# Row places loaded for three units at a time, a fifth one-hot moved to VectorE, an ELU by groups and a 16-bit count in a four-layer graph network

## The chip, the cores and the metric

The kernel runs on one core of one Trainium2 chip. The metric is the time of one execution on the device, in microseconds, median of three runs; less is better.

## The reference, cut to what matters

Four graph layers follow one another on 6250 nodes with 128 features and 100000 edges sorted by `dst`. Each layer normalises the nodes, takes a maximum with zero and adds its result to `x`. The change touches layers 0, 1 and 2:

```python
# layer 0: local mean of the neighbours (segment sum over dst), small MLP, layernorm
msg_sum = segment_sum(x[src], dst);  cnt = segment_sum(1, dst)
# layer 1: softplus messages summed by row (= src)
edge_features = concat([x[row], x[col], edge_attr])
messages   = softplus(edge_features @ W1 + b1) @ W2 + b2
aggregated = segment_sum(messages, row)
# layer 2: attention over src, at its end
h_prime = h_prime / (rowsum[:, None] + 9e-15)
return elu(h_prime)                 # x = x + elu(h_prime)
```

Layer 3 is another attention layer with four heads; nothing of it is changed.

## The kernel before, in words

Nodes lie as 49 blocks of 128 (52 with padding: `NB`), edges as 782 tiles of 128. A *pair* is one edge tile with one node block it touches; there are 830 pairs (`PAIRS`), taken in *units* of `H` = 5. For each pair a one-hot matrix of 128 x 128 is made, and TensorE multiplies it with the 128 rows of the tile, which sums the rows by node.

**The count ahead of layer 0.** To place edges in the order of their source, the kernel counts how many edges have a source in each block. VectorE makes `oh8`, the comparison of 8 x 49 elements, in a bf16 output from f32 inputs (`block_rows`, L1465), and TensorE sums it over partitions (L702), 98 steps (`STEPS`) with two buffers. Only then does VectorE begin with layer 0's one-hots. GpSimd meanwhile gathers the first rows of layer 0 (L548) into four rings of 5 buffers and then waits until a ring is free.

**Layer 1, second phase** (`messages1` on each engine, 168 units in 28 turns of `V` = 6 over rings `ring1` and `hot1`). The first phase has scattered half-done message rows, in source order, to `messages` in DRAM. For unit n:

- SyncE (`message_rows`) loads the five start rows of the unit from the table `regs` into its registers (L430), waits until the ring's place is free, and issues five transfers of 66 KB (L437).
- VectorE (`take_payload`, L1766 and L1767) takes the keys and signals `s_took`.
- GpSimd (`one_hots1`, L599) makes five one-hots and signals `s_oh1s`.
- TensorE turns them (`turn_hot`, L891), ScalarE copies them out of PSUM (L1210, L1212), TensorE multiplies with the block's own rows (`add_own`, L905).
- VectorE adds that to the rows (`add_pre`, L1773 and L1775), ScalarE makes the softplus tail (L1187 to L1189), VectorE finishes it (`soft`, L1780), TensorE sums by node (`sum_up1`, L917), VectorE adds the sums to the blocks (`add_up1`, L1754).

The order on each engine is written out by hand, with lags: in the slot of unit n TensorE does `turn_hot` and `add_own` of n-1 and `sum_up1` of n-3; ScalarE the copies of n-1 and the softplus tail of n-2; VectorE `take_payload` of n, `add_pre` of n-2, `soft` of n-3 and `add_up1` of n-4. Every engine works its list in order.

The table `regs` holds the start rows of unit pairs at

```python
return regs[row:row + 1, bass.ds(PLACES_AT + H * k + j, n)]     # PLACES_AT = 680 words
```

so that consecutive records start 5 words (20 bytes) apart; even units have one partition's row, odd units another.

**Layer 2's end** (L2016 to L2021, on ScalarE L1302). VectorE divides, splits into the part above and the part below zero, ScalarE takes the exponential of the lower part, VectorE adds the two with -1 and adds to `X`; every step is one instruction on 128 x 6656 elements, and each waits for the one before. Layer 3's statistics (L1438) follow.

Of the kernel before, what the change touches and what calls it, by code (L numbers as in the profile page):

```python
# [15 lines left out]
BF16 = mybir.dt.bfloat16  # L16
I32 = mybir.dt.int32
ALU = mybir.AluOpType
ACT = mybir.ActivationFunctionType
AX = mybir.AxisListType.X  # L20

P = 128
D = 128
N, E = 6250, 100000
BLOCKS = -(-N // P)
NB = 52
GROUPS = NB // 4
TAIL = N - (BLOCKS - 1) * P
TILES = -(-E // P)
LASTBASE = E - P  # L30
REST = E - (TILES - 1) * P
CH = -(-TILES // P)
PAIRS = TILES + BLOCKS - 1
HP = PAIRS // 2
R = 10
H = 5
ITERS = PAIRS // R
# [4 lines left out]
W2 = (ITERS2 * U + 1) * H  # L42
V = 6
UNITS = ITERS2 * U
STRIDE = 8
PLACES_AT = (UNITS // 2 + 1) * STRIDE
ITERS1 = UNITS // V
ROW = 132
NOKEY = 8191
# [2 lines left out]
HB = 8  # L52
# [11 lines left out]
IN_RANGE = "a pair's tile is a count cut off at the last tile, and its block the rest of the pair's number"  # L64
# [17 lines left out]
def repeat(eng, times, body, *tallies, peel=1, begin=0):  # L82

    peel += begin
    for k in range(begin, peel):
        before = [t.n for t in tallies]
        body(k)
    start = [t.n for t in tallies]
    per = [n - b for n, b in zip(start, before)]
    with eng.Fori(peel, times) as i:  # L90
        for t, k in zip(tallies, per):
            t.lead = (i - peel) * k
        body(i)
    for t, n, k in zip(tallies, start, per):
        t.lead, t.n = 0, n + k * (times - peel)
# [29 lines left out]
def gnn_kernel(nc, x, src, dst, edge_attr_128, L0_gnn_W1, L0_gnn_b1, L0_gnn_W2, L0_gnn_b2, L0_gnn_gamma,  # L125
               L0_gnn_beta, L1_gnn_W1, L1_gnn_b1, L1_gnn_W2, L1_gnn_b2, L1_gnn_U1, L1_gnn_ub1, L1_gnn_U2,
               L1_gnn_ub2, L1_gnn_gamma, L1_gnn_beta, L2_gnn_W, L2_gnn_attn, L3_gnn_weight, L3_gnn_att, out):
    with ExitStack() as ctx:
        def sb(name, shape, dt=F32):
            return ctx.enter_context(nc.sbuf_tensor(name, shape, dt))  # L130
# [11 lines left out]
        messages = nc.dram_tensor("messages", [E, ROW], F32, kind="Internal").ap()  # L142
# [4 lines left out]
        X = sb("X", [P, NB, D])  # L147
        Hn = sb("Hn", [P, NB, D])
        ACC = sb("ACC", [P, NB, 130])
        BT = sb("BT", [P, NB, D])  # L150
        CT = sb("CT", [P, NB, D])
# [9 lines left out]
        iota = sb("iota", [P, PAIRS])  # L161
# [10 lines left out]
        pay = sb("pay", [P, PAIRS, 2])  # L172
        src_idx = sb("src_idx", [P, W2], I32)
        pos_idx = sb("pos_idx", [P, W2], I32)
        regs = sb("regs", [P, PLACES_AT + UNITS // 2 * H], I32)
        s_shift = sb("s_shift", [P, W2])
        payS = sb("payS", [P, W2, 2])
        dst_idx = pos_idx
# [9 lines left out]
        lnp = sb("lnp", [P, H, D])  # L188
        lnq = sb("lnq", [P, H, D])
# [61 lines left out]
        dstF = accw[:, 2688:3584].rearrange("p (c e) -> p c e", e=P)  # L251
        hiF = accw[:, 3584:4480].rearrange("p (c e) -> p c e", e=P)
        hiT = s_shift[:, 0:W2]
        posT = payS_flat[:, 0:896]
        posF = rows[:, :, :].rearrange("p r f -> p (r f)")[:, 0:896].rearrange("p (c e) -> p c e", e=P)
        sel = btw[:, 0:CH * PAIRS].rearrange("p (c n) -> p c n", n=PAIRS)
# [151 lines left out]
        def spread(col, n, w=D):  # L408

            return col.unsqueeze(2).to_broadcast([P, n, w])  # L410
# [10 lines left out]
        def places_of(row, parity, k, j=0, n=H):  # L421

            row += 32 * parity
            return regs[row:row + 1, bass.ds(PLACES_AT + H * k + j, n)]

        def message_rows(sp, i):

            for u in range(V):
                n = V * i + u
                _, places = nc.values_load_multi_w_load_instructions(  # L430
                    places_of(64, u % 2, V // 2 * i + u // 2), engines=[mybir.EngineType.SP], min_val=0, max_val=LASTBASE,
                    skip_runtime_bounds_check_because=IN_RANGE)
                if not first(i):
                    sp.wait_ge(s_seg1, n - V + 1)
                    sp.wait_ge(s_took, n - V + 1)
                for q in range(H):
                    sp.dma_start(ring1[u][:, q, :], messages[bass.ds(places[q], P), :]).then_inc(s_edge[u], 16)  # L437


        @block.sync  # L440
# [74 lines left out]
        def _(pool):  # L515
# [75 lines left out]
            def one_hots1(i):  # L591
                for u in range(V):
                    n = V * i + u
                    pool.wait_ge(s_took, n + 1)
                    if not first(i):
                        pool.wait_ge(s_seg1, n - V + 1)
                    pool.sem_inc(s_idle, 1)
                    for q in range(H):
                        last = nc.gpsimd.tensor_scalar(hot1[u][:, q, :], iota[:, 0:P], key[:, u * H + q:u * H + q + 1],  # L599
                                                       None, ALU.is_equal)  # L600
                    last.then_inc(s_oh1s, 1)
# [471 lines left out]
        def _(act):  # L1073
# [224 lines left out]
            repeat(act, ITERS2, attend)  # L1298
            act.wait_ge(s_fin2, 1)
            nc.scalar.activation(small[:, 6, :], small[:, 6, :], ACT.Exp).then_inc(s_fin2a, 1)  # L1300
            act.wait_ge(s_fin2, 2)
            nc.scalar.activation(BT[:, :, :], BT[:, :, :], ACT.Exp).then_inc(s_fin2a, 1)  # L1302


            act.wait_ge(s_wdone[2], 1)
# [37 lines left out]
        def _(dve):  # L1343
            done = Tally(dve, s_dve)

            def step(ins):

                done(ins)
                done.wait()
# [45 lines left out]
            def place_units(order, tmpp=tmpp):  # L1395

                for parity in range(2):
                    row = order + 32 * parity
                    step(v.tensor_copy(regs[row:row + 1, PLACES_AT:PLACES_AT + H * ITERS].rearrange(
                        "p (k q) -> p k q", q=H), by_unit(tmpp, row, parity)))  # L1400

            def pairs(pe_count, order):

                for c in range(CH):
                    last = v.tensor_scalar(gbf[:, c, :], iota[:, :], rise[:, c:c + 1], None, ALU.is_gt)
                last.then_inc(s_ask0, 1)
                dve.wait_ge(s_pe0, pe_count)
                for half in range(2):
                    step(v.tensor_scalar(kpair[:, half * HP:half * HP + HP], PS[2 + half][:, 0:HP],
                                         float(TILES - 1), None, ALU.min))  # L1410
                step(v.tensor_tensor(bpair, iota[:, :], kpair, ALU.subtract))
                number_units(order)
                step(v.tensor_scalar(tmpp, kpair, float(P), float(LASTBASE), ALU.mult, ALU.min))
                place_units(order)
# [48 lines left out]
            def block_rows(to, at, n, counts=iota):  # L1463

                v.tensor_tensor(to, counts[:, 0:BLOCKS].unsqueeze(1).to_broadcast([P, n, BLOCKS]),  # L1465
                                hiT[:, bass.ds(at, n)].unsqueeze(2).to_broadcast([P, n, BLOCKS]),
                                ALU.is_equal).then_inc(s_oh8, 1)

            def histogram(i):
                for q in range(2):  # L1470
                    if not first(i):
                        dve.wait_ge(s_hist, 2 * i + q - 1)
                    block_rows(oh8[q], HB * (2 * i + q), HB)
            repeat(dve, STEPS // 2, histogram)
            dve.wait_ge(s_hist, STEPS)
            step(v.tensor_reduce(cnt_hi, PS[4][:, 0:HB * BLOCKS].rearrange("p (t h) -> p h t", h=BLOCKS), AX, ALU.add))
            step(v.memset(junk_hi, 1.0))
            step(v.tensor_tensor_scan(cum_hi, junk_hi, cnt_hi, 0.0, ALU.mult, ALU.add))
            step(v.tensor_tensor(base_hi, cum_hi, cnt_hi, ALU.subtract))
# [179 lines left out]
            def source_numbers():  # L1659

                number_units(64, s_block)
                for row in (64, 96):
                    v.memset(regs[row:row + 1, STRIDE * ITERS:PLACES_AT], BLOCKS - 1)
                    v.memset(regs[row:row + 1, PLACES_AT + H * ITERS:], 0)

            def source_places():

                step(v.tensor_scalar(s_place, s_tile, float(P), float(LASTBASE), ALU.mult, ALU.min))
                place_units(64, s_place)

            def source_first():

# [87 lines left out]
            def take_payload(i, u):  # L1760

                at = bass.ds(H * (V * i + u), H)
                dve.wait_ge(s_edge[u], loaded(i + 1, u))
                if not first(i):
                    dve.wait_ge(s_oh1s, V * i + u - V + 1)
                v.tensor_tensor(key[:, u * H:u * H + H], ring1[u][:, :, D + 2], s_shift[:, at], ALU.subtract)  # L1766
                v.tensor_scalar(payS[:, at, :], ring1[u][:, :, D + 1:D + 3], 1.0, None, ALU.mult  # L1767
                                ).then_inc(s_took, 1)

            def add_pre(i, u):  # L1770
# [242 lines left out]
            dve.wait_ge(s_fin2a, 1)  # L2013
            step(v.scalar_tensor_tensor(small[:, 6, :], small[:, 6, :], 9e-15, ACC[:, :, D + 1], ALU.mult, ALU.add))
            step(v.reciprocal(small[:, 6, :], small[:, 6, :]))
            step(v.tensor_tensor(BT[:, :, :], ACC[:, :, 0:D], spread(small[:, 6, :], NB), ALU.mult))  # L2016
            step(v.tensor_scalar(CT[:, :, :], BT[:, :, :], 0.0, None, ALU.max))
            v.tensor_scalar(BT[:, :, :], BT[:, :, :], 0.0, None, ALU.min).then_inc(s_fin2, 1)
            dve.wait_ge(s_fin2a, 2)
            step(v.scalar_tensor_tensor(CT[:, :, :], BT[:, :, :], -1.0, CT[:, :, :], ALU.add, ALU.add))  # L2020
            step(v.tensor_tensor(X[:, :, :], X[:, :, :], CT[:, :, :], ALU.add))  # L2021
            v.memset(small[:, 14, 0:1], 0.0).then_inc(s_wdone[2], 1)
            v.memset(small[:, 14, 1:2], 0.0).then_inc(s_xnew[2], 1)

# [187 lines left out]
```

## Time and profile before

| | |
|---|---|
| median of 3 runs | 5110.95 us (5110.47 to 5111.21) |
| the profiled execution: its time | 5098.55 us |
| its span, from the first to the last instruction | 5096.7 us |
| busy: TensorE, VectorE, ScalarE, GpSimd | 57%, 59%, 28%, 69% of the span |
| the count ahead of layer 0 | some 82 to 146 us |
| layer 1, second phase | some 2475 to 3135 us |
| layer 2's end | some 4430 to 4465 us |

Busy shares are of issued work; an engine at 60% can still be what all others wait for in one stage. The start times in the rows are from the start of the span.

### The profile page before, as it was taken

The page shows a single profiled execution, that of the slowest core. Times are in us where ns is not written, and L with a number is a line of the kernel's source. Part 1 is how long each engine was busy: PE and PEld are TensorE (multiplying, and loading weights), DVE is VectorE, ACT ScalarE, POOL GpSimd, SP SyncE. Part 2 cuts the span into 40 slices and gives each one's busy share as a digit, 9 for nine tenths or more (in the row PEclk, how much of TensorE's full clock was granted, in tenths as well). Part 3 has the DMA queues.
Part 4 walks back from the last instruction along what each step waited for, and adds up shares of the span by engine and source line. Part 5 has one row for each costly group of instructions (what it writes and reads, how often), then busy time and mean ns, then how long its engine had stood idle before and what let it go on. Part 6 is the DMA issues. An engine that isn't in the chain of part 4 may idle for free.

```text
span 5096.7 us, 89321 instructions
## 1 busy us (share of the span) xinstructions
PE 2899.9 (57%) x17877; PEld 2409.2 (47%) x17878; DVE 2994.6 (59%) x9051; ACT 1407.7 (28%) x3703; POOL 3514.3 (69%) x4308
## 2 busy tenths in 40 slices
PE   5755555553466666666688887545555555345540
PEld 1444444442366666566577776334444444334430
DVE  6775555557622222222477777666666666649995
ACT  1000000000322222222477775433333333331110
POOL 1677777773077777777788884067777777457763
PEclk7776666666788988988899999855555555558875
DMA  2111111110033333333333331021122212210001
GB/s 67 38 55 52 52 52 51 52 52 21 14 102 100 100 99 99 100 99 99 83 88 88 88 88 45 25 56 52 52 52 52 52 52 52 31 30 3 3 3 39
DMA packets 361938, 298.06 MB, mean 58 GB/s; under 512 B 82916, under 2 KB 320180, under 8 KB 361510
## 3 DMA queue, kind: packets, MB, share of 16 engines
q0 software_dynamic: 92960, 164.77, 11.8%
q1 hardware_dynamic: 264836, 131.56, 9.9%
q10 hardware_dynamic: 4098, 1.25, 0.1%
q8 instruction: 14, 0.23, 0.0%
q14 instruction: 30, 0.25, 0.0%
HBM read 230.88 MB, written 69.68 MB: 59 GB/s over the span
## 4 chain that ended last, share of the span: by engine, by line
POOL 37%; issue 28%; SPq 10%; DVE 9%; DMA 7%; PE 6%; POOLq 2%; ACT 2%; DVEq 1%; ACTq 0%
POOL mrow L548 11%; POOL rows L548 11%; SPq L437 6%; DMA messages<-mrow,pidx 6%; POOL messages L585 6%; POOL edge L652 5%; SPq L430 3%; POOL idxs L524 1%; PE PS L813 1%; POOL mrow L660 1%; POOL pidx L524 1%; DVE mrow L1438 1%; DVE CT L1465 1%; PE PS L709 1%; DVE mrow L1714 1%
## 5 line engine op out<-in xcount | busy, mean ns | idle before, releaser
L585 POOL DMA_INDIRECT messages<-mrow,pidx x830 | 816.0, 983 | 266.4 <-issue 181.4
L548 POOL DMA_INDIRECT rows<-table,idxs x840 | 805.6, 959 | 260.5 <-issue 204.1
L548 POOL DMA_INDIRECT mrow<-table,idxs x830 | 798.4, 962 | 229.4 <-issue 202.1
L836 PE MATMUL PS<-ident,onehot 128*128 128x128 f32 x830 | 235.4, 317 | 373.7 <-DVE onehot L1513 369.6
L1710 DVE TENSOR_SCALAR mrow<-pay 128x10 f32 (+1 forms) x166 | 27.3, 164 | 710.9 <-DMA messages<-mrow,pidx 710.9
L1505 DVE TENSOR_TENSOR ACC<-ACC,PS 128x129 f32 x830 | 239.8, 289 | 325.7 <-PE PS L739 230.4
L1513 DVE TENSOR_TENSOR onehot<-PS,dst_rel 128x640 f32<-128x640 f32 x474 | 386.9, 816 | 10.5
L652 POOL DMA_INDIRECT edge<-table,idxs x306 | 290.3, 949 | 86.5 <-issue 77.3
L836 PEld LDWEIGHTS PS<-ident,onehot 128*128 128x128 f32 x830 | 131.3, 158 | 403.4 <-DVE onehot L1513 198.2
L739 PE MATMUL PS<-rows,onehot 128*128 128x129 f32 x840 | 172.4, 376 | 232.7 <-DMA rows<-table,idxs 164.5
L1961 DVE SCALAR_TENSOR_TENSOR lnp<-iota,dst_rel,BT 128x128 f32<-128x128 f32 x845 | 294.7, 350 | 2.1 <-issue 1.2
L739 PE MATMUL PS<-mrow,onehot 128*128 128x129 f32 x820 | 164.4, 370 | 219.3 <-DMA mrow<-table,idxs 163.6
L905 PE MATMUL PS<-Hn,turned 128*128 x1680 | 232.3, 286 | 85.2 <-ACT turned L1210 69.5
L739 PEld LDWEIGHTS PS<-rows,onehot 128*128 128x128 f32 x840 | 152.2, 275 | 245.3 <-issue 234.4
L905 PEld LDWEIGHTS PS<-Hn,turned 128*128 128x128 f32 x1680 | 201.2, 192 | 124.6 <-issue 124.6
L1147 ACT ACTIVATE ACC<-ACC 128x6656 f32<-128x6656 f32 x1 | 5.8, 5762 | 908.0 <-DVE ACC L1591 908.0
L739 PEld LDWEIGHTS PS<-mrow,onehot 128*128 128x128 f32 x820 | 145.1, 269 | 231.8 <-issue 230.7
L879 PE MATMUL PS<-rows,onehot 128*128 128x130 f32 x840 | 211.4, 439 | 59.2 <-ACT rows L1294 37.0
L879 PE MATMUL PS<-mrow,onehot 128*128 128x130 f32 x840 | 211.4, 438 | 40.6 <-ACT mrow L1294 22.7
L837 PE MATMUL PS<-ident,edge 128*128 128x128 f32 x830 | 232.0, 311 | 0.0
L1200 ACT ACTIVATE turned<-PS 128x512 f32<-128x512 f32 (+1 forms) x249 | 113.1, 527 | 423.7 <-PE PS L837 417.7
L1200 ACT ACTIVATE rows<-PS 128x512 f32<-128x512 f32 (+1 forms) x249 | 113.1, 527 | 421.1 <-PE PS L837 406.6
(478 smaller groups left out, 8598.2 us busy)
## 6 DMA issues: line engine op xcount, KB each, us to landing
edge<-in_edge_attr_dram SPq DMA_DIRECT2D x830, 64.0 KB
rows<-messages SPq DMA_DIRECT2D x280, 66.0 KB
mrow<-messages SPq DMA_DIRECT2D x280, 66.0 KB, 1.8
pay<-messages SPq DMA_DIRECT2D x280, 66.0 KB, 1.8
rows<-table,idxs POOLq DMA_INDIRECT x840
mrow<-table,idxs POOLq DMA_INDIRECT x830, 2.5
messages<-mrow,pidx POOLq DMA_INDIRECT x830
edge<-table,idxs POOLq DMA_INDIRECT x306, 2.3
```

The lines of the kernel that those rows point to most:

```text
L437: sp.dma_start(ring1[u][:, q, :], messages[bass.ds(places[q], P), :]).then_inc(s_edge[u], 16)
L548: nc.gpsimd.indirect_dma_start(rings[h // 2][:, j % R, 0:width], None, table[:, :], bass.IndirectOffsetOnAxis(idxs[:, j:j + 1], 0)).then_i ...
L585: nc.gpsimd.indirect_dma_start(messages[:, :], bass.IndirectOffsetOnAxis(pidx[:, j:j + 1], 0), mrow[:, j, :], None, bounds_check=E - 1, oo ...
L652: nc.gpsimd.indirect_dma_start(g8[:, j, :], None, table3[:, :], bass.IndirectOffsetOnAxis(idxs[:, j:j + 1], 0)).then_inc(s_row3[k], 16)
L739: last = nc.tensor.matmul(seg_ps(h, q), onehot[:, h * H + q, :], (rows, mrow)[r][:, h * H + q, 0:129], start=True, stop=True)
L836: nc.tensor.transpose(turn_ps(q)[:, 0:P], onehot[:, h * H + q, :], ident[:, :])
L837: last = nc.tensor.transpose(turn_ps(q)[:, P:2 * P], edge[:, h * H + q, :], ident[:, :])
L879: last = nc.tensor.matmul(seg_ps(h, q, 130), onehot[:, h * H + q, :], (rows, mrow)[u // 2][:, h * H + q, 0:130], start=True, stop=True)
L905: last = nc.tensor.matmul(own_ps(q), tw[:, (h * H + q) * P:(h * H + q + 1) * P], Hn[:, bass.ds(blocks[q], 1), :].rearrange("p a f -> p (a ...
L1505: last = v.tensor_tensor(to, to, seg_ps(h, q), ALU.add)
L1513: v.tensor_tensor(onehot[:, h * H:h * H + H, :], counts[:, 0:P].unsqueeze(1).to_broadcast([P, H, P]), keys.unsqueeze(2).to_broadcast([P, H ...
L1961: done(v.scalar_tensor_tensor(lnp[:, q, :], iota[:, 0:P], src_relS[:, bass.ds(H * n + q, 1)], BT[:, bass.ds(blocks[q], 1), :].rearrange("p ...
```

## The change

In four places, otherwise nothing:

1. The row places of layer 1's second phase lie in records of 16 words (`TRIO_AT`), 15 used, one for three consecutive units. SyncE loads 15 registers at units 0 and 3 of each turn of six, in place of 5 at each unit.
2. GpSimd makes four one-hots a unit, VectorE the fifth, in `take_payload`, ahead of the signal `s_took`. VectorE waits for its own key subtraction first.
3. Layer 2's end goes by 13 groups of 512 elements on both sides of ScalarE, which makes relu(-h) and exp of its negative itself.
4. The count's inputs are bf16 copies (`iotab`, `hiTb`), with the 8 tiles innermost in both, in place of f32 with a stride of zero.

```diff
+TRIO = 3 * H
+TRIO_AT = 16
@@ one-hots for the count
+        hiTb = lnp[...].bitcast(BF16)[:, 0:W2]
+        iotab = lnq[...].bitcast(BF16)[:, 0:HB * BLOCKS].rearrange("p (h t) -> p h t", t=HB)
@@ message_rows (SyncE)
-                _, places = nc.values_load_multi_w_load_instructions(
-                    places_of(64, u % 2, V // 2 * i + u // 2), ...)
+                if u % 3 == 0:
+                    _, places = nc.values_load_multi_w_load_instructions(
+                        trio_of(64, u // 3, i), ...)
                 ...
-                    sp.dma_start(ring1[u][:, q, :], messages[bass.ds(places[q], P), :])...
+                    sp.dma_start(ring1[u][:, q, :], messages[bass.ds(places[H * (u % 3) + q], P), :])...
@@ one_hots1 (GpSimd)
-                    for q in range(H):
+                    for q in range(H - 1):
@@ rise2 (ScalarE, layer 2's end)
-            act.wait_ge(s_fin2, 2)
-            nc.scalar.activation(BT[:, :, :], BT[:, :, :], ACT.Exp).then_inc(s_fin2a, 1)
+            def rise2(i):
+                act.wait_ge(s_fin2, 2 + i)
+                act.sem_inc(s_idleA, 1)
+                at = bass.ds(4 * i, 4)
+                step(nc.scalar.activation(CT[:, at, :], BT[:, at, :], ACT.Relu, scale=-1.0))
+                act.sem_inc(s_idleA, 1)
+                nc.scalar.activation(CT[:, at, :], CT[:, at, :], ACT.Exp, scale=-1.0).then_inc(s_fin2a, 1)
+            repeat(act, GROUPS, rise2, done)
@@ histogram (VectorE)
-                    block_rows(oh8[q], HB * (2 * i + q), HB)
+                    v.tensor_tensor(oh8[q]... "p (h t) -> p h t", iotab,
+                                    hiTb[:, bass.ds(HB * (2 * i + q), HB)].unsqueeze(1).to_broadcast([P, BLOCKS, HB]),
+                                    ALU.is_equal).then_inc(s_oh8, 1)
+            v.tensor_copy(iotab, iota[:, 0:BLOCKS].unsqueeze(2).to_broadcast([P, BLOCKS, HB]))
+            step(v.tensor_copy(hiTb, hiT))
@@ source_places
-                place_units(64, s_place)
+                place_trios(64, s_place)
@@ take_payload (VectorE)
-                v.tensor_tensor(key[:, u * H:u * H + H], ring1[u][:, :, D + 2], s_shift[:, at], ALU.subtract)
-                v.tensor_scalar(payS[:, at, :], ring1[u][:, :, D + 1:D + 3], 1.0, None, ALU.mult
+                done(v.tensor_tensor(key[:, u * H:u * H + H], ring1[u][:, :, D + 2], s_shift[:, at], ALU.subtract))
+                v.tensor_scalar(payS[:, at, :], ring1[u][:, :, D + 1:D + 3], 1.0, None, ALU.mult)
+                done.wait()
+                v.tensor_scalar(hot1[u][:, H - 1, :], iota[:, 0:P], key[:, u * H + H - 1:u * H + H], None, ALU.is_equal
                                 ).then_inc(s_took, 1)
@@ layer 2's end (VectorE)
-            step(v.tensor_tensor(BT[:, :, :], ACC[:, :, 0:D], spread(small[:, 6, :], NB), ALU.mult))
-            step(v.tensor_scalar(CT[:, :, :], BT[:, :, :], 0.0, None, ALU.max))
-            v.tensor_scalar(BT[:, :, :], BT[:, :, :], 0.0, None, ALU.min).then_inc(s_fin2, 1)
-            dve.wait_ge(s_fin2a, 2)
-            step(v.scalar_tensor_tensor(CT[:, :, :], BT[:, :, :], -1.0, CT[:, :, :], ALU.add, ALU.add))
-            step(v.tensor_tensor(X[:, :, :], X[:, :, :], CT[:, :, :], ALU.add))
+            def level2(i):
+                at = bass.ds(4 * i, 4)
+                v.tensor_tensor(BT[:, at, :], ACC[:, at, 0:D], spread(small[:, 6, at], 4), ALU.mult).then_inc(s_fin2, 1)
+            repeat(dve, GROUPS, level2)
+            dve.wait_ge(s_fin2, GROUPS + 1)
+            step(v.scalar_tensor_tensor(X[:, :, :], BT[:, :, :], 0.0, X[:, :, :], ALU.max, ALU.add))
+            def add2(i):
+                at = bass.ds(4 * i, 4)
+                dve.wait_ge(s_fin2a, 2 + i)
+                done(v.scalar_tensor_tensor(X[:, at, :], CT[:, at, :], -1.0, X[:, at, :], ALU.add, ALU.add))
+            repeat(dve, GROUPS, add2, done)
+            done.wait()
```

## Rows read from the trace of the kernel before

**Rows 1.** Busy time by engine in layer 1's second phase.

```profile
2475.00:3135.00 660.00, 539.26 (x4190) 475.75 (x4190) 487.49 (x1670) 482.93 (x840) 578.40 (x840) 0.99 0.35 86
```

(Columns: stretch, its length, busy us and instructions of PE, PEld, DVE, ACT and POOL, granted clock, DMA share, GB/s.)

**Rows 2.** Who waited for L437's transfers, 2500 to 3100 us.

```profile
  DVE key L1766: 126.4, 138
```

**Rows 3.** SyncE's queue in order of time: start us, us, what.

```profile
2806.18 1.07 SPq L430
2807.54 0.33 SPq L437
...
2810.08 1.07 SPq L430
...
2814.01 0.07 SPq L430
2814.13 0.52 SPq L430
...
2817.48 0.52 SPq L430
```

**Rows 4.** SyncE's register loads, L430 (five registers), then L472 (one).

```profile
L430 SPq TENSOR_LOAD <-regs x168: 517/1068/1091, 2475.1 to 3118.1; - x168
...
L472 SPq TENSOR_LOAD <-regs x830: 262/271/482, 302.2 to 2445.6; - x166
```

**Rows 5.** TensorE in order of time, one round of the phase.

```profile
2638.64 0.76 PE L891 MATMUL PS<-ident,dst_rel 128*128 128x128 f32 x5
2639.85 1.38 PE L905 MATMUL PS<-Hn,turned 128*128 x10 [0.45 <-ACT turned L1210]
...
2642.18 0.71 PE L891 MATMUL PS<-ident,src_idx 128*128 128x128 f32 x5
```

**Rows 6.** All engines in order of time, VectorE's share of a round.

```profile
2821.03 1.38 PE L905 MATMUL PS<-Hn,turned 128*128 x10 [0.45 <-ACT turned L1210]
...
2822.33 0.16 DVE L1766 TENSOR_TENSOR key<-pay,s_shift 128x5 f32<-128x5 f32 x1 [0.20 <-DMA pay<-messages]
...
2822.54 0.68 DVE L1773 TENSOR_TENSOR mrow<-mrow,PS 128x512 f32<-128x512 f32 x1
...
2823.36 0.93 DVE L1780 SCALAR_TENSOR_TENSOR mrow<-mrow,lnp 128x640 f32<-128x640 f32 x1
...
2824.29 0.29 DVE L1754 TENSOR_TENSOR BT<-BT,PS 128x129 f32 x1
...
2824.94 0.29 DVE L1754 TENSOR_TENSOR ACC<-ACC,PS 128x129 f32 x1
```

**Rows 7.** VectorE's one comparison of this shape, at the start.

```profile
10.87 0.29 DVE L1365 TENSOR_SCALAR ident<-iota,lane 128x128 f32<-128x128 f32 x1
```

**Rows 8.** The count's last steps on VectorE, and GpSimd's wait.

```profile
143.00 1.07 DVE L1465 TENSOR_TENSOR CT<-iota,s_shift 128x392 bf16<-128x392 f32 x2 [0.22 <-PE PS L702]
144.29 1.08 DVE L1465 TENSOR_TENSOR CT<-iota,s_shift 128x392 bf16<-128x392 f32 x2 [0.21 <-PE PS L702]
...
159.83 0.95 POOL L548 DMA_INDIRECT rows<-table,idxs  x1 [27.47 <-PE PS L739]
```

**Rows 9.** Layer 2's end in order of time.

```profile
4429.98 7.09 DVE L2016 TENSOR_TENSOR BT<-ACC,small 128x6656 f32<-128x6656 f32 x1
4437.11 3.63 DVE L2017 TENSOR_SCALAR CT<-BT 128x6656 f32<-128x6656 f32 x1
...
4444.43 5.75 ACT L1302 ACTIVATE BT<-BT 128x6656 f32<-128x6656 f32 x1 [15.28 <-DVE BT L2018]
...
4464.50 0.06 DVE L2022 MEMSET small<- 128x1 f32 x1
```

**Rows 10.** Layer 1's end: loops over groups of 512, and a table load.

```profile
3226.63 7.31 DVE L1889 TENSOR_TENSOR BT<-BT,lnp 128x512 f32<-128x512 f32 x12
3227.36 7.36 ACT L1251 ACTIVATE CT<-BT 128x512 f32<-128x512 f32 x12 [4.74 <-DVE BT L1889]
...
3234.93 1.28 ACT L1256 ACT_TABLE_LOAD   x1
```

More of the change, by code:

```diff
@@ L174, in gnn_kernel @@
         pos_idx = sb("pos_idx", [P, W2], I32)
-        regs = sb("regs", [P, PLACES_AT + UNITS // 2 * H], I32)
+        regs = sb("regs", [P, PLACES_AT + UNITS // V * TRIO_AT], I32)
         s_shift = sb("s_shift", [P, W2])
@@ L253, in gnn_kernel @@
         hiT = s_shift[:, 0:W2]
+        hiTb = lnp[:, :, :].rearrange("p a f -> p (a f)").bitcast(BF16)[:, 0:W2]
+        iotab = lnq[:, :, :].rearrange("p a f -> p (a f)").bitcast(BF16)[:, 0:HB * BLOCKS].rearrange(
+            "p (h t) -> p h t", t=HB)
         posT = payS_flat[:, 0:896]
@@ L424, in places_of, with trio_of @@
             return regs[row:row + 1, bass.ds(PLACES_AT + H * k + j, n)]
+        def trio_of(row, half, i):
+            row += 32 * half
+            return regs[row:row + 1, bass.ds(PLACES_AT + TRIO_AT * i, TRIO)]
         def message_rows(sp, i):
@@ L429, in message_rows @@
                 n = V * i + u
-                _, places = nc.values_load_multi_w_load_instructions(
-                    places_of(64, u % 2, V // 2 * i + u // 2), engines=[mybir.EngineType.SP], min_val=0, max_val=LASTBASE,
-                    skip_runtime_bounds_check_because=IN_RANGE)
+                if u % 3 == 0:
+                    _, places = nc.values_load_multi_w_load_instructions(
+                        trio_of(64, u // 3, i), engines=[mybir.EngineType.SP], min_val=0, max_val=LASTBASE,
+                        skip_runtime_bounds_check_because=IN_RANGE)
                 if not first(i):
@@ L436, in message_rows @@
                 for q in range(H):
-                    sp.dma_start(ring1[u][:, q, :], messages[bass.ds(places[q], P), :]).then_inc(s_edge[u], 16)
+                    sp.dma_start(ring1[u][:, q, :], messages[bass.ds(places[H * (u % 3) + q], P), :]).then_inc(s_edge[u], 16)
         @block.sync
@@ L1400, in place_units, with place_trios @@
                         "p (k q) -> p k q", q=H), by_unit(tmpp, row, parity)))
+            def place_trios(order, table):
+                whole = PAIRS // (2 * TRIO)
+                for half in range(2):
+                    row = order + 32 * half
+                    v.tensor_copy(regs[row:row + 1, PLACES_AT:PLACES_AT + TRIO_AT * whole].rearrange(
+                        "p (i q) -> p i q", q=TRIO_AT)[:, :, 0:TRIO],
+                        table[row:row + 1, 0:2 * TRIO * whole].rearrange(
+                            "p (i a q) -> p i a q", a=2, q=TRIO)[:, :, half, :])
+                    at = 2 * TRIO * whole + TRIO * half
+                    n = min(TRIO, PAIRS - at)
+                    step(v.tensor_copy(regs[row:row + 1, PLACES_AT + TRIO_AT * whole:PLACES_AT + TRIO_AT * whole + n],
+                                       table[row:row + 1, at:at + n]))
             def pairs(pe_count, order):
@@ L1472, in histogram @@
                         dve.wait_ge(s_hist, 2 * i + q - 1)
-                    block_rows(oh8[q], HB * (2 * i + q), HB)
+                    v.tensor_tensor(oh8[q].rearrange("p t h -> p (t h)").rearrange("p (h t) -> p h t", t=HB), iotab,
+                                    hiTb[:, bass.ds(HB * (2 * i + q), HB)].unsqueeze(1).to_broadcast([P, BLOCKS, HB]),
+                                    ALU.is_equal).then_inc(s_oh8, 1)
+            v.tensor_copy(iotab, iota[:, 0:BLOCKS].unsqueeze(2).to_broadcast([P, BLOCKS, HB]))
+            step(v.tensor_copy(hiTb, hiT))
             repeat(dve, STEPS // 2, histogram)
             dve.wait_ge(s_hist, STEPS)
-            step(v.tensor_reduce(cnt_hi, PS[4][:, 0:HB * BLOCKS].rearrange("p (t h) -> p h t", h=BLOCKS), AX, ALU.add))
+            step(v.tensor_reduce(cnt_hi, PS[4][:, 0:HB * BLOCKS].rearrange("p (h t) -> p h t", t=HB), AX, ALU.add))
             step(v.memset(junk_hi, 1.0))
@@ L1663, in source_numbers @@
                     v.memset(regs[row:row + 1, STRIDE * ITERS:PLACES_AT], BLOCKS - 1)
-                    v.memset(regs[row:row + 1, PLACES_AT + H * ITERS:], 0)
+                v.memset(regs[96:97, PLACES_AT + TRIO_AT * (PAIRS // (2 * TRIO)) + PAIRS % TRIO:], 0)
             def source_places():
                 step(v.tensor_scalar(s_place, s_tile, float(P), float(LASTBASE), ALU.mult, ALU.min))
-                place_units(64, s_place)
+                place_trios(64, s_place)
             def source_first():
```

## The prediction

> **What bounds the kernel now.** I read the page's slices first, then the busy times by stretch, since each layer has its own limit. The change touches three stretches, so I looked for what each waits for.
>
> Layer 1's second phase: no engine is full. GpSimd, the busiest, has 578 of 660 us [rows 1]. VectorE's first instruction of a unit waits 126.4 us of 600 for transfers [rows 2], its one large wait, while the DMA share is 0.35 [rows 1]. So the transfers are late because they are issued late. SyncE's queue in order of time shows it: load, five issues, load, five issues, without a hole [rows 3]. Between two long loads lie 3.90 us, between two short ones 3.35 us; less the load that is 2.83 us for the rest both times. The 168 loads run from 2475.1 to 3118.1 us [rows 4], 643.0/167 = 3.85 us a unit: this queue is the bound and sets the pace for 168 units.
>
> The lengths of the loads have a pattern: two short (0.52), then six long (1.07). A record starts at word 5k, the same k for two units in a row, so one k in four starts on 16 bytes, and that is one pair of units in four. A load of five registers thus costs 0.52 from such a start and 1.07 from others, and one of a single register 0.27 [rows 3, 4]. The mean load is (3 x 1.07 + 0.52)/4 = 0.93, and 3.85 - 0.93 = 2.92 is the rest of a unit, the turn of the loop included.
>
> The count: VectorE and TensorE hand two buffers to and fro in 1.29 us for two steps [rows 8]. GpSimd then waits 27.5 us for the first ring to be summed [rows 8], and from there on gathers without a stop; so this stretch is on the path, as long as the wait lasts.
>
> Layer 2's end: from 4429.98 to 4464.50 us VectorE and ScalarE work one after the other, 34.5 us, all else idle [rows 9].
>
> **The change, part by part.**
>
> *Trio loads.* All records now start on 16 bytes. The aligned load of five takes what two single ones take (0.52 to 2 x 0.27): I read it as four registers in one access and the fifth in another. Fifteen are then three fours and three singles, 6 x 0.26 = 1.56 us. Bounds: 1.04 if the last three come in one access; 15 x 0.27 = 4.05 if each register is a load of its own, with 3 x 1.07 = 3.2 between. I take 1.56, the kind the aligned row is. Two units in three also lose the load's address arithmetic, 0.07 to 0.1 [rows 3], 0.06 in the mean. SyncE then needs 2.92 - 0.06 + 1.56/3 = 3.38 us a unit (3.21 to 4.21), and no longer sets the pace. The first load delays the stage once, by some 0.8 us.
>
> Of this load the Trainium skill ("Runtime: NRT & Kernel Launch", Instruction fetch mechanics) says that it costs about 200 ns a register even in bulk. The unaligned rows agree (1.07/5), the aligned ones don't (0.52/5). By the rule fifteen are 3.0 us, SyncE stays at 3.86, this part gives nothing, and the time would be 5092; its chance is counted with rival A.
>
> *What is late next.* TensorE. A round in which it waited for no one-hot: turned at 2638.64, own product from 2639.85 (0.45 of waiting for ScalarE's copy in it), next turning at 2642.18: 3.54 us [rows 5]. It turns unit n only after the sum of n-2, so this handshake is in each round. GpSimd's five one-hots of 578.40/840 = 0.69 are 3.44 us [rows 1], nearly the same; that is where part 2 comes in.
>
> *The fifth one-hot.* GpSimd falls to four, 2.75 us, and has slack of 0.8. VectorE gains one comparison, 0.29 us long [rows 7] and some 0.20 in its pipeline (VectorE's additions of 0.29 us start 0.22 apart [rows 6]). Does it fit? The own product ends at 2821.03 + 1.38 = 2822.41; VectorE adds it at 2822.54, goes to `soft` at 2823.36 and to the five sums at 2824.29, the fourth starts at 2824.94, so the fifth ends near 2825.45 [rows 6]. Then come keys and payload (0.2 from 2822.33 to 2822.54 for both, say 0.26) and 0.20 to 0.29 for the one-hot: 3.5 to 3.6 us after the product's end, when the next product ends 3.54 later. It just fits; the wait for its own keys is covered by the payload copy behind them. Behind it in the queue stands `add_pre`, for which TensorE's next product waits, so every excess is paid. Bounds for a round: 3.49 (TensorE alone, its shortest steps) and 3.75 (0.2 of the comparison exposed). I take 3.60.
>
> The stage: (3.85 - 3.60) x 168 = 42.0 us saved (60 to 17).
>
> *Count.* One f32 element of a two-input operation costs 7.09/6656 = 1.065 ns, of a one-input operation 3.63/6656 = 0.545 ns [rows 9]: 8 bytes read a step both times. Two bf16 inputs are half the bytes, so I take the half: 392 x 0.52 = 0.204 us less for each step. The loop passes one buffer through VectorE, TensorE and back, so a turn loses it once, 1.29 to 1.08; 49 turns save 10.0 us. The two casts ahead cost some 1.0 us (845 and 392 elements at 0.545 ns with their starts). Net 9.0 us saved; bounds -1.0 (no faster) and 19 (both steps of a turn gain). All of it goes into GpSimd's wait of 27.5 us. No row shows a two-input 16-bit operation, so this is the softest term. The Trainium skill ("VectorE: DVE Perf Modes", Mode 2×_1P) wants 16-bit elements with step 1, which the new order has and a broadcast innermost would not.
>
> *Layer 2's end.* New: 13 products of 512, at 7.31/12 = 0.609 each in such a loop [rows 10], 7.9; one pass of 7.09; 13 sums at 0.609, 7.9: 22.9 us, and with handovers 23.2 in place of 34.5. Gone are two passes of 3.63, one of 7.09 and the wait for ScalarE, and the loops cost 0.8 each over one long instruction. ScalarE needs two steps of some 0.61 [rows 10] and a wait in each group, 1.3 us or 17 in all, beginning at 4430.7: done at 4448, ahead of VectorE's last sum at 4452.5. Saved 11.3 us (11.6 to 9).
>
> *Table of places.* Four copies in place of two, once, the short ones at 0.1 to 0.2 us: 0.3.
>
> **The sum.** 42.0 + 9.0 + 11.3 - 0.8 - 0.3 = 61.2 us. The profiled execution took 5098.55 (span 5096.7), so it would come to 5037.4; the median lies 12.4 higher, and 5110.95 - 61.2 gives 5050 us.
>
> **Rivals.**
>
> A, the load stays dear: fifteen registers at the unaligned price, 3.2 us. SyncE at 2.86 + 1.07 = 3.93, 13 us slower in the stage; with the other parts' 19 saved, 5105. For it: three loads in four cost this now; against: none of those is aligned. 10%.
>
> B, slower than before: each register as a load of 0.27, 4.05 us in all. SyncE needs 2.86 + 1.35 = 4.21, 60 us more, net 5152. It decides from a load of about 3.3 us on, where the stage's loss eats the 19 of the other parts. Against it speaks the aligned row, five for the price of two. 4%.
>
> C, VectorE becomes the bound, as priced: rounds of 3.75, 17 us saved in place of 42: 5075. For it: its chain fits with nothing to spare. Against: `soft` took 0.93 in the row I used and is often shorter. 16%.
>
> D, 16 bits don't speed up the comparison: 10 us lost, 5060. It lies in the range and may come with any other; 20% alone or with others.
>
> E, relu and exp don't share a table on ScalarE: 26 loads of 1.28 [rows 10] are 33 us, ScalarE ends near 4482, and the part costs 18 instead of saving 11: 5079. Against: the square after the logarithm needed none, the square root did [rows 10]. 5%.
>
> **How the numbers follow.** The forecast with its own range (5026 to 5065) has 65%, C 16%, A 10%, E 5%, B 4%. Low end: rounds of 3.49 (60), 12 for the count, 11.6 at layer 2's end, less 1: 5027, taken as 5026. The high end has to take in C and E and some of D beside them: 5090; outside stay A, B and a little more. A change under 0.2% (10 us) can't be told from none here. Faster by over 0.2%: the forecast, C, E and a part of A, 86%. Same: most of A, 10%. Slower: B, 4%.
>
> **What the next profile would show.** Right: L430 has 56 loads of 1.0 to 1.6 us; SyncE's queue has holes in which it waits for `s_seg1`; VectorE's wait for transfers falls from 126 us to under 40; the turnings lie 3.6 us apart; the stage takes some 608 us in place of 650. The count ends near 136 us, GpSimd's wait falls to 18, and all of layer 0 shifts. Layer 2's end takes 23 us with no table load in it. Wrong if the load takes over 3 us (A, B); if TensorE's product waits for VectorE's `add_pre` in each round (C); if the count's step stays at 0.56 (D); or if the gain of the count is given back ahead of layer 1, because GpSimd was not what layer 0 waits for.

## The result and the profile after

The changed kernel takes 5030.4 us (median of 4 runs, 5029.3 to 5033.1) against 5110.7 (5108.0 to 5111.2) on the same chip: a ratio of 0.9845, 95% interval 0.9828 to 0.9862. It is faster by 80 us where 61 were forecast, inside the range of 5026 to 5090.

The profiled execution took 5031.3 us, its span 5029.3, against 5096.7 before. The page of the profile follows back the chain of work that ended last: SyncE's queue held 10% of the span in it before and TensorE 6%; now SyncE's queue has none and TensorE has 15%.

**Layer 1's second phase.** First SyncE's load of fifteen registers, then who waited for the transfers from 2500 to 3050 us, then what SyncE's own queue waited for:

```profile
L441 SPq TENSOR_LOAD <-regs x56: 1363/1374/1579, 2473.9 to 3048.6; - x56
```

```profile
  DVE key L1802: 4.2, 8
```

```profile
SPq L448 <- PE PS L928: 30.7, 52, 1.0
```

A load of fifteen takes 1.37 us, where five took 1.07 three times in four [rows 4]. VectorE's wait for transfers fell from 126.4 us [rows 2] to 4.2, and SyncE, which waited for nothing in this stage before, now waits for TensorE to free the ring.

Busy times (columns as in [rows 1]) from 2500 to 3050 us:

```profile
2500.00:3050.00 550.00, 478.90 (x3939) 442.10 (x3937) 522.35 (x1730) 450.75 (x787) 445.79 (x630) 1.00 0.43 97
```

GpSimd went from 88% [rows 1] to 81%, VectorE from 74% to 95%. TensorE in order of time, to be set beside [rows 5]:

```profile
2801.55 0.71 PE L902 MATMUL PS<-ident,onehot 128*128 128x128 f32 x5
...
2802.71 1.38 PE L916 MATMUL PS<-Hn,turned 128*128 x10 [0.45 <-ACT turned L1221]
...
2803.92 1.28 PE L928 MATMUL PS<-pay,src_idx 128*128 128x129 f32 x10
...
2805.04 0.71 PE L902 MATMUL PS<-ident,edge 128*128 128x128 f32 x5
```

Turning to own product 1.16, to the sums 1.21, to the next turning 1.12: 3.49 us, and the distance from turning to turning averages 3.49 at every one of the six places of the loop. Before they were scattered around 3.85, with 3.49 the shortest. The 0.45 us in brackets is TensorE's wait for ScalarE's copy, which stands in each round. Together these steps are what this text calls the handshake of TensorE and ScalarE.

**The count ahead of layer 0**, VectorE's steps and GpSimd's restart, to be set beside [rows 8]:

```profile
133.13 0.88 DVE L1505 TENSOR_TENSOR CT<-lnq,lnp 128x392 bf16<-128x392 bf16 x2 [0.21 <-PE PS L713]
...
134.22 0.87 DVE L1505 TENSOR_TENSOR CT<-lnq,lnp 128x392 bf16<-128x392 bf16 x2 [0.21 <-PE PS L713]
...
135.30 0.36 DVE L1505 TENSOR_TENSOR CT<-lnq,lnp 128x392 bf16<-128x392 bf16 x1 [0.21 <-PE PS L713]
...
151.21 0.95 POOL L559 DMA_INDIRECT rows<-table,idxs  x1 [17.97 <-PE PS L750]
```

A turn takes 1.09 us in place of 1.29, and GpSimd restarts at 151.2 in place of 159.8.

**Layer 2's end** in order of time, to be set beside [rows 9]:

```profile
4372.23 7.91 DVE L2057 TENSOR_TENSOR BT<-ACC,small 128x512 f32<-128x512 f32 x13
4373.03 0.63 ACT L1317 ACTIVATE CT<-BT 128x512 f32<-128x512 f32 x1 [1.64 <-DVE BT L2057]
4373.78 0.63 ACT L1319 ACTIVATE CT<-CT 128x512 f32<-128x512 f32 x1
...
4380.17 7.09 DVE L2060 SCALAR_TENSOR_TENSOR X<-BT,X 128x6656 f32<-128x6656 f32 x1
...
4387.30 7.91 DVE L2065 SCALAR_TENSOR_TENSOR X<-CT,X 128x512 f32<-128x512 f32 x13
...
4390.67 0.63 ACT L1319 ACTIVATE CT<-CT  x1
4395.28 0.06 DVE L2068 MEMSET small<- 128x1 f32 x1
```

From 4372.23 to 4395.28 are 23.1 us in place of 34.5. ScalarE alternates relu and exp without a table load and is done 4 us ahead of VectorE.

### The profile page after: what moved, and what is told of

Read it like the earlier page. It is cut to its first block, busy times and chain, and to the rows that moved or that the text cites. A ratio compares the mean times of both kernels' runs of the same rounds, so it can differ in the third digit from the quotient of the medians.

```text
span 5029.3 us, 89493 instructions
## 1 busy us (share of the span) xinstructions
PE 2879.2 (57%) x17877; PEld 2411.2 (48%) x17878; DVE 3039.8 (60%) x9244; ACT 1415.8 (28%) x3728; POOL 3422.4 (68%) x4140
## 4 chain that ended last, share of the span: by engine, by line
POOL 37%; issue 26%; PE 15%; DVE 8%; DMA 6%; ACT 3%; POOLq 2%; DVEq 1%; SPq 0%; ACTq 0%
POOL mrow L559 12%; POOL rows L559 11%; DMA messages<-mrow,pidx 6%; POOL messages L596 5%; POOL edge L663 5%; PE PS L916 5%; PE PS L928 4%; ACT turned L1221 2%; POOL idxs L535 1%; PE PS L902 1%; PE PS L824 1%; POOL mrow L671 1%; PE PS L860 1%; PE PS L862 1%; POOL pidx L535 1%
## 5 line engine op out<-in xcount | busy, mean ns | idle before, releaser
L1549 DVE TENSOR_TENSOR onehot<-PS,dst_rel 128x640 f32<-128x640 f32 x474 | 387.1, 817 | 11.3
```

Source lines behind the costliest of these rows:

```text
L1549: v.tensor_tensor(onehot[:, h * H:h * H + H, :], counts[:, 0:P].unsqueeze(1).to_broadcast([P, H, P]), keys.unsqueeze(2).to_broadcast([P, H ...
```

## The experiments

Kernels that ran side by side shared a chip and the runs of the kernel before, whose median was 5110 us on some chips and 5100 on others; so ratios are compared, not times. The ratios of two kernels from different groups can be told apart only where their intervals, of some 5 to 9 us to each side, lie apart. The stage times below are taken from each trace in the same way: the count from the span's start to its last matmul's end; layer 1's second phase from the last scatter's end to the end of the addition that joins the two accumulators; layer 2's end from the reciprocal's end to the memset behind it. The two gather stretches run from GpSimd's restart to the end of the division of layer 0's sums, and from layer 2's first scores to the reciprocal.

| kernel | ratio to before (95%) | count | layer 1, 2nd | layer 2's end | layer 0 gathers | layer 2 gathers |
|---|---|---|---|---|---|---|
| before, its profile | 1 | 145.9 | 671.9 | 34.5 | 1050.6 | 1141.9 |
| before_again | 1.0000 (0.9991 to 1.0009) | 146.5 | 672.2 | 34.5 | 1055.6 | 1144.5 |
| changed kernel | 0.9845 (0.9828 to 0.9862) | 137.3 | 612.0 | 23.1 | 1055.2 | 1146.7 |
| five_on_gpsimd | 0.9849 (0.9836 to 0.9861) | 136.1 | 613.4 | 23.1 | 1052.5 | 1141.6 |
| unit_loads | 0.9967 (0.9955 to 0.9980) | 137.4 | 671.6 | 23.1 | 1049.9 | 1145.5 |
| trio_off_by_one | 0.9971 (0.9961 to 0.9981) | 136.2 | 674.2 | 23.1 | 1052.5 | 1144.3 |
| unit_windows | 0.9893 (0.9877 to 0.9910) | 137.4 | 635.1 | 23.1 | 1049.3 | 1144.8 |
| count_f32 | 0.9867 (0.9851 to 0.9883) | 146.1 | 612.6 | 23.1 | 1054.3 | 1149.2 |
| elu_whole | 0.9869 (0.9852 to 0.9885) | 136.5 | 612.5 | 34.5 | 1056.2 | 1149.3 |
| sum_behind_turn | 0.9897 (0.9880 to 0.9913) | 137.5 | 637.3 | 23.1 | 1053.7 | 1147.2 |
| first_two | 0.9790 (0.9777 to 0.9803) | 137.6 | 579.3 | 23.1 | 1049.5 | 1145.1 |
| first_two_five_on_gpsimd | 0.9806 (0.9793 to 0.9820) | 137.3 | 593.2 | 23.1 | 1049.3 | 1142.4 |
| first_two_numbers_early | 0.9788 (0.9775 to 0.9802) | 137.3 | 578.8 | 23.1 | 1049.3 | 1148.6 |

**before_again.** The kernel before, unchanged.

> The kernel before, once more, for the size of the scatter between executions and between profiles. Both theories: ratio 1.000 within 0.002. If executions differ as the medians and the profile did (5110.95 against 5098.55), a second profile shows in which stage 12 us come and go: layers 0 and 2, where GpSimd's gathers have lengths of 0.94 to 1.3 us, rather than layer 1's second phase, which should repeat its 672 us within 2.

The ratio is 1.0000, but single executions lie between 5097 and 5111 us, and this profile's span is 5108.9 against 5096.7. Of these 12 us layer 0's gathers hold 5.0, the scatters of layer 1's first phase 2.0 and layer 2's gathers 2.6; layer 1's second phase repeats within 0.3. The table shows the same two gather columns vary by 7 and 8 us over kernels that don't differ there.

**five_on_gpsimd.** Only the trio loads remain in the second phase.

```diff
-                    for q in range(H - 1):
+                    for q in range(H):
                         last = nc.gpsimd.tensor_scalar(hot1[u][:, q, :], ...)
-                v.tensor_scalar(hot1[u][:, H - 1, :], iota[:, 0:P], key[:, u * H + H - 1:u * H + H], None, ALU.is_equal
-                                ).then_inc(s_took, 1)
```

> The changed kernel with the fifth one-hot back on GpSimd; only the trio loads remain in layer 1's second phase. Queue theory (SyncE's loads set the pace before): GpSimd's five comparisons of 0.60 to 0.70 need some 3.5 us a unit, just above TensorE's 3.49, so a round of 3.50 to 3.60 and 5 to 20 us more than the changed kernel: 5035 to 5050. Work theory (the gain came from taking work off GpSimd, the busiest engine): the round is back at 3.8 and the time at 5085 or more.

The stage takes 613.4 us against 612.0, below the 5 to 20 us more that I expected. So the move of the fifth one-hot, by itself a whole part of the change, was worth 1.4 us. GpSimd is busy nearly throughout without it, from 2500 to 3050 us

```profile
2500.00:3050.00 550.00, 479.38 (x3946) 442.82 (x3945) 492.02 (x1576) 451.05 (x788) 545.14 (x788) 1.00 0.39 97
```

with 545 of 550 us, but TensorE's handshake runs at the same 3.49 beside it. (That GpSimd could go on shorter rounds even so shows in first_two_five_on_gpsimd.)

**unit_loads.** Loads of five a unit from 20-byte records as before; the one-hot stays on VectorE.

```diff
-                if u % 3 == 0:
-                    _, places = nc.values_load_multi_w_load_instructions(trio_of(64, u // 3, i), ...)
+                _, places = nc.values_load_multi_w_load_instructions(
+                    row_places(u % 2, V // 2 * i + u // 2), ...)     # PLACES_AT + 5 * k
```

> The changed kernel with loads of five registers for each unit from records 20 bytes apart, as before; the fifth one-hot stays on VectorE. Queue theory: SyncE needs 3.85 us a unit again, the stage is back at 670 us, and the time at 5088 to 5092. Work theory: the stage keeps most of its gain, 5030 to 5045.

The stage is back at 671.6 us: the whole gain of the second phase hangs on the loads. The work theory falls with these two runs.

**trio_off_by_one.** Each record one word further.

```diff
-            return regs[row:row + 1, bass.ds(PLACES_AT + TRIO_AT * i, TRIO)]
+            return regs[row:row + 1, bass.ds(PLACES_AT + 1 + TRIO_AT * i, TRIO)]
```

> The changed kernel with every trio record one word further, so that no load of fifteen registers starts on 16 bytes. If the start decides the price (five cost 0.52 from an aligned and 1.07 from another start, 0.21 a register), fifteen cost 3.2 us in place of 1.37, SyncE needs 2.86 + 1.07 = 3.93 a unit, and the time is 5095 to 5108. If loading three units at once is what helps, whatever the start: 1.4 to 1.6 us, and 5030.

**unit_windows.** One load a unit, from aligned starts, with up to two words too many.

```diff
+        def window_of(row, half, i, k):
+            row += 32 * half
+            return regs[row:row + 1, bass.ds(PLACES_AT + TRIO_AT * i + 4 * k, H + k)]
```

> The changed kernel with one load for each unit again, but from aligned starts: units 0 and 3 load 5 words, 1 and 4 load 6, 2 and 5 load 7 (one and two of them unused). It gives the price of an aligned load of 5, 6 and 7 registers. If four registers come in one access and each further one costs an access of 0.26: 0.52, 0.78, 1.04, mean 0.78, and SyncE at 2.92 + 0.78 = 3.70 sets the pace: 35 us more than the changed kernel, 5065. If pairs come in one access: 0.52, 0.52, 0.78, mean 0.61, round 3.53, 5037.

The loads of the two kernels, the first with fifteen registers from an unaligned start, the second with five, six and seven from aligned ones (shortest, median and longest in ns):

```profile
L441 SPq TENSOR_LOAD <-regs x56: 3063/3074/3254, 2467.2 to 3103.8; - x56
```

```profile
L445 SPq TENSOR_LOAD <-regs x166: 518/727/936, 2472.0 to 3071.9; - x166
```

Fifteen unaligned ones cost 3.07, 0.27 + 14 x 0.20, as five did with 0.27 + 4 x 0.20 = 1.07: I read this as an access for each. Aligned, five, six and seven cost 0.52, 0.73 and 0.94: 0.21 for each register after the first four, and 0.31 for those four together. Fifteen fit the same reading if each further four come in one access too: 0.31 + 2 x 0.21 + 3 x 0.21 = 1.36, measured 1.37. So the start is what counts, and loading three units at once without it would have lost the whole gain (674.2 us). The stage with mean loads of 0.73 takes 635.1 us, between the others: the queue's pace, 2.92 + 0.73 = 3.65 for 168 units, is 613 us, and the remaining 22 are the stage's beginning and end, as in the kernel before (672 - 168 x 3.85 = 25).

**count_f32.** The count's inputs in f32.

```diff
-                    v.tensor_tensor(oh8[q]... "p (h t) -> p h t", iotab, hiTb[...], ALU.is_equal).then_inc(s_oh8, 1)
-            v.tensor_copy(iotab, ...);  step(v.tensor_copy(hiTb, hiT))
+                    block_rows(oh8[q], HB * (2 * i + q), HB)
```

> The changed kernel with the count's inputs in f32 as before. If layer 0 waits for the count (GpSimd's 27.5 us): 8.6 us more, 5039. If the gain is given back within layer 0, as half of it seems to be in the two profiles (8.6 at GpSimd's restart, 4.0 at the end of layer 0): 4 us more or less, 5034.

The count ends at 146.1 in place of 137.3, 8.8 us, and GpSimd restarts at 160.0 in place of 151.2. The ratio is 0.9867, 11 us over the changed kernel's, but the two intervals overlap, so the times alone don't exclude that only 4 us remain. Between the first two profiles half of the gain seemed to be lost in layer 0 (1050.6 and 1055.2 us of gathers); before_again has 1055.6 with the old count, so that lies within the scatter of the gathers: over the table they take 1053.5 us on average with the old count and 1051.7 with the new.

**elu_whole.** Layer 2's end in whole instructions.

```diff
-            repeat(act, GROUPS, rise2, done)
+            act.wait_ge(s_fin2, 2)
+            nc.scalar.activation(BT[:, :, :], BT[:, :, :], ACT.Exp).then_inc(s_fin2a, 1)
```

(with VectorE's six whole instructions in place of its two loops)

> The changed kernel with layer 2's end in whole instructions as before. The stage stands alone on the path: 11.4 us more, 5042. Rival: what follows hides a part of it, under 6 us more.

34.5 in place of 23.1 us. The ratio, 0.9869, is 12 us over the changed kernel's, with intervals that overlap a little. In the traces before and after nothing hides the stage: VectorE's statistics for layer 3 begin 0.3 us behind its last memset both times (4464.78 and 4395.57 us).

**sum_behind_turn.** Another order of TensorE's list.

```diff
-                    for of, lag in ((turn_hot, 1), (add_own, 1), (sum_up1, 3)):
+                    for of, lag in ((turn_hot, 1), (sum_up1, 4), (add_own, 1)):
```

> The changed kernel with TensorE's list in layer 1's second phase in another order: turn n-1, sum of n-4, own product of n-1, in place of turn n-1, own product of n-1, sum of n-3. ScalarE's copy (0.45 us of waiting in each round) then lies behind the sum. If the handshake of TensorE and ScalarE is the bound at 3.49: the round falls until VectorE (some 3.3 to 3.45 us of work) or the later reload of the ring holds it, 3.35 to 3.45, and 5010 to 5025. If VectorE is the bound already (it is idle 1% of the stage): no change, 5030. If the ring's reload comes too late: slower, 5040 to 5060.

A miss: slower than the changed kernel, 637.3 us in the stage. ScalarE's copy is hidden, as meant, but from 2500 to 3050 us

```profile
DVE BT L1791 <- PE PS L928: 57.8, 73, 0.9
...
PE PS L902 <- POOL onehot L610: 24.6, 27, 1.0
...
DVE key L1803 <- DMA rows<-messages: 14.3, 24, 0.8
```

VectorE waits for the sums, which now come behind the turning, TensorE waits for one-hots, which it now wants 1.1 us sooner, and the transfers wait for a ring place freed later. A wait of 0.45 was traded for three others; SyncE's queue waited as well, 51 us for TensorE. No run takes these waits apart, so which of them holds the others stays open.

**first_two.** The turned one-hots are handed over as two and three.

```diff
-            return PS[4 + q // 3][:, P * (q % 3):P * (q % 3) + P]
+            return PS[4][:, P * q:P * q + P] if q < 2 else PS[5][:, P * (q - 2):P * (q - 1)]
-                for part in ((0, 1, 2), (3, 4)):
+                for part in ((0, 1), (2, 3, 4)):
```

(ScalarE's copies are 256 and 384 wide, and `add_own` waits at q = 0 and 2.)

> The changed kernel with the turned one-hots handed over as two and three in place of three and two: ScalarE's first copy starts one turning earlier and is 256 wide in place of 384, so that TensorE's own product starts some 0.25 us sooner in each round. If the handshake of TensorE and ScalarE is the bound at 3.49 (each round 1.16 + 1.21 + 1.12): 3.24 for TensorE, then VectorE holds the round at some 3.35 (its pieces in the trace, 3.46, less 0.1 in which it waits for ScalarE): 20 to 25 us less, 5005 to 5012. If VectorE is the bound already: no change, 5030.

It beats both kernels: 0.9790 of the kernel before, where the changed kernel has 0.9845 (its 4993.0 us, 4991.1 to 4994.6, belong to a chip on which the kernel before takes 5099.5). The stage falls by 32.7 us to 579.3, more than I expected. TensorE in order of time:

```profile
2804.28 0.71 PE L902 MATMUL PS<-ident,dst_rel 128*128 128x128 f32 x5
2805.22 1.38 PE L916 MATMUL PS<-Hn,turned 128*128 x10 [0.23 <-ACT turned L1221]
2806.43 1.28 PE L928 MATMUL PS<-mrow,edge 128*128 128x129 f32 x10
2807.55 0.71 PE L902 MATMUL PS<-ident,src_idx 128*128 128x128 f32 x5
```

The round is 3.27, with the first step at 0.94 in place of 1.16 and the others unchanged. So the handshake was the bound of the changed kernel, and VectorE, 95% busy, was not. Part of what was counted as its time was elastic: `soft` took 0.86 us on average from 2500 to 3000 us in the changed kernel and 0.82 here; where the rest came from isn't shown.

The queue of the first part is back beside it. SyncE waits for nothing in the whole stage, as in the kernel before, and its loads

```profile
L441 SPq TENSOR_LOAD <-regs x56: 1363/1374/1585, 2465.4 to 3007.8; - x56
```

come every (3007.8 - 2465.4)/55 = 9.86 us, 3.29 for each of three units; that is its 2.83 us for the rest of a unit and 1.37/3. TensorE's rounds from 2500 to 3010 us are also 3.29 on average: most are 3.27, some longer. So SyncE's queue sets the mean pace again, 0.02 above the handshake.

**first_two_five_on_gpsimd.** The same, with the fifth one-hot on GpSimd.

> The same, but with the fifth one-hot back on GpSimd. In the changed kernel the move of that one-hot was worth 1.4 us, since TensorE's handshake lay at 3.49 beside it. With the handshake shortened, GpSimd's five comparisons (578 us for 168 units, 3.44 a unit) should hold the round at 3.46 to 3.50: 5026 to 5031, and the move is worth 15 to 25 us. If the move never pays: the same as first_two.

593.2 against 579.3 us: now the move is worth 13.9 us in the stage, where it was worth 1.4. Between the medians it is 8 us (5001.1 and 4993.0), below the 15 to 25 that I expected. GpSimd, 99% busy, held the round at 3.37 on average, less than the 3.46 to 3.50 I expected: its five comparisons are recorded with 3.34 us a unit here (495.90/742 for one, 2500 to 3000 us) and with 3.46 in five_on_gpsimd (545.14/788), so an engine that is busy 99% was not yet at its shortest there.

**first_two_numbers_early.** VectorE's block numbers loaded ahead of `soft`.

```diff
+                    blocks = numbers1(*at4) if at4 else None
+                    if at3:
+                        soft(*at3)
+                    if at4:
+                        add_up1(*at4, blocks)
```

> first_two, and VectorE loads the block numbers of its sums ahead of soft in place of behind it (some 0.6 us of its queue, of which about 0.15 show between soft and the first sum). If VectorE is the bound after first_two: a round 0.1 to 0.15 shorter, until SyncE at 2.86 + 1.37/3 = 3.32 holds it: 5 to 15 us less than first_two. If something else is: the same as first_two.

578.8 against 579.3 us: no difference. VectorE's queue alone isn't the bound after first_two. The run can't tell more, since SyncE's queue has no wait here either and keeps its pace of 3.29, and TensorE still waits 0.23 us for ScalarE's copy in each round. No run shortens SyncE's queue and the handshake further.

## Why the prediction was right, and where it was off

*What bounds the kernel.* Right: unit_loads and five_on_gpsimd, run on one chip, put the second phase's gain on SyncE's queue (0.3 us without the trio loads, 58.5 with them alone).

*Trio loads.* Right in kind. The load costs 1.37 where 1.56 was taken, within 1.04 to 4.05; the reading of the aligned row, four registers in one access and single ones behind, was borne out by loads of five, six, seven and fifteen. The some 200 ns a register that the Trainium skill states ("Runtime: NRT & Kernel Launch", Instruction fetch mechanics) agree with the unaligned starts (3.07 us for fifteen), though the passage doesn't speak of loads from SBUF, which these are; from the aligned start fifteen cost 92 ns each, and there the measurement decides. Rivals A and B are out: trio_off_by_one shows that A's load (3.07 us) would have come true one word further on, though the stage would have been 2 us longer than before and not 13, since SyncE's unit took 3.86 us and not 3.93.

*What is late next, and the fifth one-hot.* TensorE was rightly named as next, with GpSimd close beside it; the size was off, and this is the term that missed: I took a round of 3.60 and had 3.49 as the low bound; the rounds are 3.49. The stage gained 59.9 us, not 42.0 less 0.8. The 3.60 came from VectorE's chain, and that part of the mechanism was wrong: I had read it from a round in which `soft` took 0.93, and laid it end to end against TensorE's: "every excess is paid". In the changed kernel VectorE goes through in 3.49 with room, as first_two at 3.27 shows, so rival C had no ground. The 3.54 that I read for TensorE alone was 0.05 over its shortest round, all of it in the step from turning to own product (1.21, then 1.16); with the queue gone as bound each round takes the shortest. The reason that I gave for the handshake also names the wrong unit: TensorE turns unit n behind the sum of n-3, not of n-2, by the lags written above. And the sign that I gave, "some 608 us in place of 650", counts the rounds alone; by that count the stage went to some 590, and the 612 of the table, which has its beginning and end too, must not be set beside it.

*The part I priced together with it.* The move of the one-hot was said to be needed because GpSimd's 3.44 was "nearly the same". It was worth 1.4 us.

*Count.* Right: 8.6 us against 9.0. VectorE's step takes 0.36 us, 0.57 less the 0.20 worked out from bytes; rival D is out. That the gain was not given back is what count_f32's trace and the gathers of the table say; the times alone leave it open.

*Layer 2's end.* Right: 11.5 us against 11.3, no table load (rival E), ScalarE done ahead of VectorE. The working lists a whole pass of 7.09 among what is gone; three such passes stood there before, and three stand there after, two of them in loops. The total of 22.9 us was added up rightly from the new rows.

*The sum.* 59.9 + 8.6 + 11.5 = 80.0 us, and the medians differ by 80.3; so close an agreement is partly luck, since the interval of the ratio runs from some 71 to 88 us. The low end of my range, by its own terms (60, 12, 11.6, less 1), comes to 5028 and not 5027. The two profiles differ by 67.4 only, since the profiled execution of the kernel before was one with short gathers: over the other stages the changed kernel's profile is 12.5 us longer, of which the two gather stretches hold 4.6 and 4.8, less than the 7 and 8 us by which they vary over the table. Setting the sum against the median was right; setting the forecast's 61 beside the profile's 67 would flatter it.

## What to carry to other kernels

Where every engine has idle time and transfers come late, read the issuing queue in order of time, its register loads included: their price can hang on where the record starts. When a bound goes, take for the next one the shortest round that the old trace shows, not its mean, if the scatter came from the bound that goes; here that was 3.49 us. Then look again at the first one: after first_two SyncE's queue was the pace once more. Work moved off an engine that stands level with another bound pays nothing until that one is moved too: the same edit was worth 1.4 us in the stage before the handshake was cut and 13.9 after.

## What the runs showed of the hardware

A load of registers from SBUF on SyncE took 0.27 us for the first register and 0.20 for each further one from an unaligned start (1.07 for 5, 3.07 for 15); from a start on 16 bytes loads of 5, 6, 7 and 15 took 0.52, 0.73, 0.94 and 1.37, which fits 0.31 for the first four together and 0.21 for each further four or single one. A comparison of two bf16 inputs on VectorE took 0.36 us for 392 elements per partition. GpSimd's comparisons of 128 x 128 were recorded with 0.69 us in one kernel and 0.67 in another, with the engine 99% busy in both. GpSimd's gathers over layer 0, some 1050 us, took 5.0 us more in one execution than in another of the same program, and lay 7 us apart over all kernels.
